# Three small attentions as one stream over (layer, batch) instead of one block per layer

## The edit

The three attentions become one list of 12 pairs of attention and batch, with 256 units in one unrolled loop. Each engine has a table that says at which step of the loop it does which other job. These jobs are the turns of context, x and the normalised rows, the projections of one batch, the value bias, the output projection, the weight splits and the norms; TensorE takes at most one of them in two steps. All use one PSUM bank (7). Within a batch and half the units run over four heads that share one product with the values; its four results land on the four groups of 32 rows where the output projection wants them, and the rows of Wo are loaded in the matching order, so the placing matmuls are gone. The sums' reciprocals are spread by GpSimd and transposed once, in place of a transpose, a copy, a matmul with a selection matrix and a second copy. Scores have four PSUM banks (two before), the mask is multiplied in place in PSUM, and the exponential writes over its input in a ring of six. The value bias is added to the values, and not to the output. The norms' reciprocal roots, the normalising, the low parts and the bias on x are GpSimd's, batch by batch, and were VectorE's, ScalarE's and GpSimd's over all batches at once. The MLP's first half stands at steps 258 to 271 and its second at 278 to 288, between and behind the last jobs of the stream. Its weights are fetched and split while the stream runs. Nothing behind the MLP changes.

```diff
-        unit = [(g, b, j) for g in range(4) for j in range(G) for b in range(B)]
-        last = [(g + 1) * B * G - 1 for g in range(4)]
...
-                            rows = slice(KROWS * j, KROWS * (j + 1))
-                            for qt in range(2):
-                                c = b * S + qt * P
-                                mm = nc.tensor.matmul(PS[:, s % 2, qt * S:(qt + 1) * S], q_st[rows, g, c:c + P],
-                                                      k_st[rows, g, b * S:(b + 1) * S], start=True, stop=True)
-                            mm.then_inc(score_done, 1)
...
-                            if s == last[g] + LV + 5:
-                                t.wait_ge(o_mul, m * 4 + (b0("o_mul") + g + 1))
-                                for b in range(B):
-                                    mm = nc.tensor.matmul(PS[32 * g:32 * g + 32, 4 + b // 2, (b % 2) * S:(b % 2 + 1) * S],
-                                                          ident[:, 32 * b:32 * b + 32], of_sb[:, g % 2, :],
-                                                          start=True, stop=True)
-                                mm.then_inc(o_placed, 1)
...
+    BLK = [(a, b) for a in range(3) for b in range(B)]
+    NBLK = len(BLK)
+    UNIT = [(n, m, k, c) for n, (a, b) in enumerate(BLK) for m in range(2) for k in range(GRP[a]) for c in range(4)]
+    NU = len(UNIT)
+    FIRST = [UNIT.index((n, 0, 0, 0)) for n in range(NBLK)]
+    LAST = [UNIT.index((n, 1, GRP[BLK[n][0]] - 1, 3)) for n in range(NBLK)]
+    NOB = 2 * NBLK
+    OB_FIRST = [UNIT.index((ob // 2, ob % 2, 0, 0)) for ob in range(NOB)]
+    OB_LAST = [UNIT.index((ob // 2, ob % 2, GRP[BLK[ob // 2][0]] - 1, 3)) for ob in range(NOB)]
...
+    def window(u):
+        n, m, k, c = UNIT[u]
+        if HDS[BLK[n][0]] == 8:
+            return PAD + VSTEP * (4 * m + k) - 8 * k
+        return PAD + VSTEP * (8 * m + 4 * k + c) - 16 * k
...
+    LX, LT, LC, LV = 2, 3, 4, 5
+    def evac_on_v(u):
+        return additive(u) and u % 8 in (0, 2, 3, 4, 6)
...
+    MISC = [("c", 0, 0), ("x", 0, 0), ("k", 0, 0), ("q", 0, 0), ("bv", 0, 0), ("v", 0, 0)]
+    N_PRE = len(MISC)
...
+    for ob in range(NOB):
+        e = OB_LAST[ob]
+        for eng, at, what in (("v", 3, "recip"), ("p", 3, "spread"), ("pe", 5, "rx"), ("a", 6, "oc"), ("v", 7, "of"),
+                              ("a", 8, "oh"), ("p", 8, "ol")):
+            put(eng, e + at, what, ob)
...
+    def place(job, s):
+        while s in taken:
+            s += 1
+        taken.update((s, s + 1))
+        slot[job] = s
+        return s
+    def window_free(n):
+        return LAST[n - NVW] + LV + 1 if n >= NVW else 0
+    NORM_AT, WSPLIT_AT = {}, {}
+    s0 = 0
+    for b in range(1, B):
+        for kind in ("c", "x", "k", "q", "v"):
+            s0 = place((kind, 0, b), max(s0, window_free(blk(0, b))) if kind == "v" else s0) + 2
+    WSPLIT_AT[1] = s0 + 2
+    for a in range(3):
+        for b in range(B):
+            so = place(("o", a, b), LAST[blk(a, b)] + 10)
+            NORM_AT[a, b] = so + 2
+            st = place(("h", a + 1, b), so + (12 if a == 0 else 7))
+            if a < 2:
+                sq = place(("q", a + 1, b), st + 4)
+                sk = place(("k", a + 1, b), sq + 2)
+                if b == 0:
+                    place(("bv", a + 1, 0), sk + 1)
+                sv = place(("v", a + 1, b), max(sk + 2, window_free(blk(a + 1, b))))
+        if a == 0:
+            WSPLIT_AT[2] = sv + 2
+    MISC += [j for s, j in sorted((s, j) for j, s in slot.items())]
...
+    for j, s in slot.items():
+        put("pe", s, "misc", j)
+        put("v", s + 1, "evac", j)
+        if j in SI:
+            put("a", s + 2, "split", j)
+            put("p", s + 2, "split", j)
...
+    MLP_W1 = {0: [258, 260, 262, 263, 264, 265, 267, 268], 1: list(range(278, 286))}
+    MLP_W2 = {0: [270, 271], 1: [287, 288]}
...
+            def scores(u):
+                n, m, k, c = UNIT[u]
+                g, rows = stack_rows(u)
+                if m == 0:
+                    t.wait_ge(stack_ld[n % 2][g], 64 * (n // 2 + 1))
+                if u >= 4:
+                    t.wait_ge(max_done, u - 3)
+                else:
+                    t.wait_ge(misc_free, N_PRE)
+                for qt in range(2):
+                    mm = nc.tensor.matmul(PS[:, u % 4, qt * S:(qt + 1) * S], q_st[rows, n % 2, g, m, qt * P:(qt + 1) * P],
+                                          k_st[rows, n % 2, g, m, :], start=True, stop=True)
+                mm.then_inc(score_done, 1)
+            def values(u):
+                n, m, k, _ = UNIT[u]
+                a, b = BLK[n]
+                ob = 2 * n + m
+                if k == 0 and m == 0:
+                    t.wait_ge(misc_free, MI["v", a, b] + 1)
+                if k == 0 and ob >= 1:
+                    t.wait_ge(oc_done, ob)
+                for x in range(u, u + 4):
+                    wait_evac(t, ("t", x))
+                for tt in range(2):
+                    for x in range(u, u + 4):
+                        c = x - u
+                        mm = nc.tensor.matmul(PS[32 * c:32 * c + 32, 6, 0:S],
+                                              v_win[:, n % NVW, tt, window(x):window(x) + 32], pt[:, x % 8, tt * S:(tt + 1) * S],
+                                              start=(k == 0 and tt == 0), stop=(k == GRP[a] - 1 and tt == 1))
+                mm.then_inc(pv_done, 1)
...
+            for s in range(STEPS):
+                if s < NU:
+                    scores(s)
+                i = s - LT
+                if 0 <= i < NU:
+                    w = ("t", i)
+                    take_turn(w)
+                    t.wait_ge(exp_done, i + 1)
+                    for tt in range(2):
+                        for qt in range(2):
+                            mm = nc.tensor.transpose(turn_bank(w)[:, tt * S + qt * P:tt * S + (qt + 1) * P],
+                                                     W[:, i % 6, qt * S + tt * P:qt * S + (tt + 1) * P], ident[:])
+                    mm.then_inc(turn_done, 1)
+                i = s - LV
+                if 0 <= i < NU and i % 4 == 3:
+                    values(i - 3)
+                for w in due["pe"].get(s, ()):
+                    if w[0] == "rx":
+                        ob = w[1]
+                        take_turn(w)
+                        t.wait_ge(spread, ob + 1)
+                        for qt in range(2):
+                            mm = nc.tensor.transpose(turn_bank(w)[:, qt * P:(qt + 1) * P], rspread[:, ob % 2, qt, :], ident[:])
+                        mm.then_inc(turn_done, 1)
+                    elif w[0] == "misc":
+                        misc(w[1])
+                    elif w[0] == "w1":
+                        up(w[1], w[2])
+                    else:
+                        down(w[1], w[2])
...
+                    a_.wait_ge(max_done, i + 1)
+                    col = c * GRP[BLK[n][0]] + k
+                    for qt in range(2):
+                        e = nc.scalar.activation(W[:, i % 6, qt * S:(qt + 1) * S], W[:, i % 6, qt * S:(qt + 1) * S], ACT.Exp,
+                                                 bias=nmax[:, i % 4, qt:qt + 1], scale=-1.0,
+                                                 accum_out=sums[:, ob % 4, qt, col:col + 1])
+                    e.then_inc(exp_done, 1)
+                for w in due["a"].get(s, ()):
+                    if w[0] == "oc":
+                        ob = w[1]
+                        a_.wait_ge(pv_done, (OB_LAST[ob] + 1) // 4)
+                        if ob >= 2:
+                            a_.wait_ge(ol_done, ob - 1)
+                        nc.scalar.activation(of_sb[:, ob % 2, :], PS[:, 6, 0:S], ACT.Copy).then_inc(oc_done, 1)
+                    elif w[0] == "oh":
+                        ob = w[1]
+                        n, m = divmod(ob, 2)
+                        wait_evac(a_, ("rx", ob))
+                        if n >= 2:
+                            a_.wait_ge(misc_full, MI[("o",) + BLK[n - 2]] + 1)
+                        nc.scalar.activation(o_hi[:, n % 2, m, :], of_sb[:, ob % 2, :], ACT.Copy).then_inc(oh_done, 1)
...
+                i = s if additive(s) else s - 1
+                todo = 0 <= i < NU and not (additive(i) and not additive(s))
+                if todo:
+                    n, m, k, c = UNIT[i]
+                    ml = mask_load(*BLK[n])
+                    if i >= 6:
+                        v.wait_ge(turn_done, TI["t", i - 6] + 1)
+                    if i >= 4:
+                        v.wait_ge(exp_done, i - 3)
+                    if additive(i):
+                        v.wait_ge(score_done, i + 1)
+                        if i == FIRST[n]:
+                            v.wait_ge(mask_ld[ml % 2], 16 * (ml // 2 + 1))
+                    else:
+                        v.wait_ge(mul_done, i - NMUL + 1)
+                        if i == FIRST[n]:
+                            v.wait_ge(ma_ready, ml - 3)
+                e = s - LC
```

(221 more changed lines are left out.)

1123 lines of the change are left out of this document (559 added, 564 removed).

## What the kernel has to compute

```python
def layer0(x, ctx, mask, ...):               # 32 query heads of 8, 8 key/value heads
    q = heads(x @ Wq + bq); k = heads(ctx @ Wk + bk); v = heads(ctx @ Wv + bv)
    attn = softmax(q @ k.T / sqrt(8) + mask)
    x = (attn @ v) @ Wo + bo + x
    return layer_norm(x, 1e-6) * gamma + beta

def layer1(x, ctx, ltor_mask, cross_mask, ...):   # 16 heads of 16
    x = x + attention(ln1(x), ln1(x), ltor_mask) @ w_ao + b_ao   # scores*mask - 10000*(1-mask)
    x = x + attention(ln2(x), ctx, cross_mask) @ w_co + b_co
    return x + gelu(ln3(x) @ w1 + b1) @ w2 + b2

def layer2_and_3(x, ctx, ctx, ...):          # 16 heads of 128, 257 keys, twice each
    x = x + cross(ln1(x), ctx); x = x + cross(ln2(x), ctx)
    return x + gelu(ln_mlp(x) @ w_fc1 + b_fc1) @ w_fc2 + b_fc2
```

## The kernel as it stood

| | |
|---|---|
| time, median of 3 | 2219.87 us (2216.6 to 2229.33) |
| the profiled execution's own time | 2239.23 us |
| its span | 2237.4 us |
| TensorE matmul busy | 2017.5 us, 90% |
| VectorE busy | 1450.5 us, 65% |
| ScalarE busy | 1264.6 us, 57% |
| GpSimd busy | 572.5 us, 26% |
| first DMA issue of the large layers' loop | 743.9 us |

### Its profile

One profiled execution on the slowest core, in us unless ns is written; L12 is line 12 of the kernel. 1 busy time (PEld: TensorE's weight loads), 2 busy tenths in 40 slices (PEclk: granted clock), 3 DMA queues, 4 the chain that ended last, 5 costly groups with the idle time before them and its releaser, 6 DMA issues.

```text
span 2237.4 us, 42976 instructions
## 1 busy us (share of the span) xinstructions
PE 2017.5 (90%) x13256; PEld 1669.9 (75%) x13256; DVE 1450.5 (65%) x3765; ACT 1264.6 (57%) x3416; POOL 572.5 (26%) x691
## 2 busy tenths in 40 slices
PE   7989859869887899999899999689999989999977
PEld 5545545546456689999799999578899978899966
DVE  4566668667666566666666666656666666666664
ACT  4567728646653466666466665336666646666631
POOL 2000020012002243334343333214333334333320
PEclk7697977788798899999999999899999999999999
DMA  5110024014101110010010010100100100100000
GB/s 155 39 40 1 1 66 98 19 34 122 37 8 52 55 39 20 19 38 20 19 39 19 19 37 20 45 16 20 39 19 19 38 20 20 38 19 19 24 1 20
DMA packets 58418, 76.54 MB, mean 34 GB/s; under 512 B 6033, under 2 KB 51361, under 8 KB 58274
## 3 DMA queue, kind: packets, MB, share of 16 engines
q1 hardware_dynamic: 58274, 74.83, 11.8%
HBM read 48.59 MB, written 1.05 MB: 22 GB/s over the span
## 4 chain that ended last, share of the span: by engine, by line
PE 55%; DVE 5%; ACT 3%; issue 3%; DVEq 0%; POOL 0%; ACTq 0%
PE PS L1314 16%; PE PS L1330 8%; PE PS L1343 8%; PE PS L1252 7%; PE PS L1227 7%; PE PS L1241 4%; PE PS L847 2%; PE PS L1300 1%; DVE vr_lo L1625 1%; ACT hf L864 1%; ACT vr_hi L1423 1%; DVE gb_lo L888 1%; DVE nmaxb L1657 1%; PE PS L1348 1%; ACT shared L1445 0%
## 5 line engine op out<-in xcount | busy, mean ns | idle before, releaser
L631 ACT ACTIVATE pr<-sm,nmax 128x256 f32<-128x256 f32 x512 | 254.1, 501 | 66.6 <-DVE nmax L702 66.6
L1445 ACT ACTIVATE shared<-PS,nmaxb 128x257 f32<-128x257 f32 x512 | 238.7, 473 | 78.9 <-DVE nmaxb L1657 78.6
L1537 POOL TENSOR_TENSOR shared<-shared,rsb 128x512 f32<-128x512 f32 x256 | 267.0, 1043 | 0.0
L1431 ACT ACTIVATE pT_hi<-PS 128x512 fp32r<-128x512 f32 x256 | 153.2, 599 | 159.3 <-PE PS L1241 158.1
L549 PE MATMUL PS<-ident,pr 128*128 128x128 f32 x1024 | 197.9, 324 | 12.2 <-ACT pr L631 9.7
L1535 POOL TENSOR_TENSOR p_key<-shared,rsb 128x2 f32 (+1 forms) x256 | 49.8, 194 | 555.8 <-DVE rsb L1662 555.8
L1636 DVE TENSOR_TENSOR pT_lo<-PS,pT_hi 128x512 fp32r<-128x512 f32 x256 | 175.1, 684 | 23.0 <-ACT pT_hi L1431 23.0
L1657 DVE TENSOR_REDUCE nmaxb<-PS 128x2 f32<-128x514 f32 x256 | 175.7, 686 | 6.9 <-PE PS L1227 6.7
L536 PE MATMUL PS<-k_st,q_st 32*128 32x256 f32 (+1 forms) x512 | 148.9, 378 | 28.3 <-DVE smul L711 16.6
L549 PEld LDWEIGHTS PS<-ident,pr 128*128 128x128 f32 x1024 | 126.5, 160 | 60.3 <-issue 33.7
L1330 PE MATMUL PS<-pT_hi,vr_hi 128*128 128x256 f32 x512 | 156.2, 305 | 12.7 <-DVE vr_lo L1625 9.7
(11 more groups left out here) (236 smaller groups left out, 6009.2 us busy)
## 6 DMA issues: line engine op xcount, KB each, us to landing
stage_k<-in_wk SPq DMA_DIRECT2D x32, 256.0 KB, 3.5
stage_v<-in_wv SPq DMA_DIRECT2D x32, 256.0 KB, 4.4
stage_q<-in_wq SPq DMA_DIRECT2D x32, 256.0 KB, 4.2
stage_o<-in_wo SPq DMA_DIRECT2D x32, 256.0 KB, 2.8
q_st<-q_hi SPq DMA_DIRECT2D x48, 128.0 KB, 2.6
q_st<-q_lo SPq DMA_DIRECT2D x48, 128.0 KB, 2.6
k_st<-k_hi SPq DMA_DIRECT2D x48, 128.0 KB, 2.7
k_st<-k_lo SPq DMA_DIRECT2D x48, 128.0 KB, 2.7
```

Source lines behind the costliest of these rows:

```text
L631: e = nc.scalar.activation(pr[:, i % 4, qt * S:(qt + 1) * S], sm[:, i % 3, qt * S:(qt + 1) * S], ACT.Exp, bias=nmax[:, i % 4, qt:qt + 1], ...
L1445: e = nc.scalar.activation(pb[:, sl, qt, 0:S + 1], PS[:, 2 * (s % 2) + qt, 0:S + 1], ACT.Exp, bias=nmaxb[:, sl, qt:qt + 1], accum_out=sumb ...
L1537: nc.gpsimd.tensor_tensor(pb[:, sl, :, 0:S], pb[:, sl, :, 0:S], rsb[:, sl, :].unsqueeze(2).to_broadcast([P, 2, S]), ALU.mult).then_inc(nor ...
```

## Timing with the edit

Run time went down by 4.3%.

The changed kernel takes 2125.2 us (median of 4, 2119.76 to 2131.22), and the kernel before took 2218.23 us in the same comparison. The ratio is 0.9574, 95% interval 0.9524 to 0.9624: faster, by 93 us. The profiled execution took 2120.13 us, with a span of 2118.2 us.

The account below looks back on a forecast made before the run. TensorE paces layer 0, no engine is full in the other attentions, and serial work between loops is removed. 27 + 249 + 243 + 55 = 574 us against 742, 168 less; minus 15 for waits, 153: 2220 - 153, about 2067 us, range 2015 to 2130.

Parts of the forecast that it names:

- the serial stretches: Between the loops and at the start and MLP: serial work moves into the stream of units; chance of faster by over 0.5%: 0.95.
- The base of the sum: Small layers of the kernel before: they take the first 742 us of the span, and the rest stays as it is.
- The two gaps between the layers: Stretches where no unit runs, the first from 268 to 337 us: the two cost about 138 us.
- The stream: All units after the change: 249 us for layer 0 and 243 us for the other 128 units, waits taken off separately.
- Layer 0's part: First 128 units of the stream: 1.75 us each plus 25 us of other TensorE jobs, 249 us.
- layer 1's: Last 128 units of the stream: 1.9 us each, ScalarE's 1.6 plus its share of splits and copies, 243 us.
- The 15 us: Whole stream: waits between in-order engines at steps that hold several jobs, about 15 us taken off the gain.
- Its units: Layer 0's 128 units in the new stream: 1.75 us each; before, 1.78 us a unit with TensorE setting the pace.
- The other work in it: Layer 0's part of the stream: TensorE jobs other than the units, 25 us.
- What follows the last unit: End of the small layers: the last norm and what of the MLP isn't hidden, 55 us.
- The strongest way to the other side: Each block's output-to-stack-DMA chain fails to hide: 17 us in each of 11 hand-overs, near 2255 us; slower: 0.03.
- the start: Beginning of the kernel: 27 us to the first unit after the change, where the start added 38 us before.

## Afterwards

### Why the prediction was right about the direction and too high in the gain

The gain comes from the stretches in which the kernel before had drained its engines, and from TensorE work that is gone, and not from cheaper units: an exponential takes 501 ns after and 504 ns before, the mask's product 696 and 688 ns. That the overlap is what carries the change was shown by a run: without it the kernel took 2252.39 us, 127 us more. The removed placing matmuls, put back as a cost, returned 25 of the 93 us. The small layers end at 624 us after. Before, they ended at 744 us in the profile that the prediction used and at 722 us in a second profile of the same kernel, and the large layers' key projections spanned the same time to 0.3 us. Against the second profile, of one execution, the 98 us divide as follows. The middle column is the changed kernel with the overlap undone: no unit runs during the hand-overs.

| stretch | before | overlap undone | after |
|---|---|---|---|
| start to the first unit | 38 | 25 | 25 |
| three loops of units | 208 + 127 + 126 = 461 | 205 + 105 + 118 = 428 | 528, one stream |
| two hand-overs between layers | 68 + 57 = 125 | 130 + 102 = 232 | in the stream |
| last scores to the large layers | 98 | 71 | 71 |
| sum | 722 | 756 | 624 |

- The ends give 40 us: the first unit needs only batch 0, and the MLP's first half and its weights no longer wait for the last norm. No run tested the ends by themselves.
- The loops give 33 us. Each loop before broke off between its two halves, with 12, 14 and 14 us without a score, and placed its outputs with 96 matmuls. A like number of matmuls put back into the changed kernel cost 25 us, though TensorE was busy with them for 60. The break and the placing weren't taken apart in the loops, so how the 33 us divide stays open. All in all TensorE is busy for 531 us in the small layers after, 590 before, where the placing matmuls alone kept it busy for 52.
- Hiding the hand-overs gives 25 us: 125 us in the open became 100 us of longer stream (528 against 428). With the overlap undone and all else kept, the kernel took 2252.39 us, 127 us more than the changed one and 36 more than before. This is the largest single effect that a run showed, and it shows that the change lives by its overlap: its hand-over, batch by batch with the norms on GpSimd, takes 232 us in the open, in the order that was run, where the old one took 125. TensorE waited there 97 us for GpSimd's normalised rows.

Point by point:

**That the serial stretches would move under the units, and the kernel be faster: right.** The time, 2125.2 us, lies near the upper end of the forecast range, and the gain was 93 us where 153 were forecast.

**The base of the sum, 742 us for the small layers: too high by 20 us.** The prediction subtracted its new sum from this. It was read from one profiled execution of 2239.23 us, when the median stood beside it at 2219.87 us, and the gain was then taken from the median. The second profile of the kernel before gave 722 us at a time of 2217.98 us. In the first, the granted clock of TensorE in layer 0's first 114 us was 0.74; in the second it was 0.87 over the same stretch. The lower level held with TensorE busy to about 97 us in the first and to about 63 us in the second. At 45 matmuls in 10 us there against 78 at full speed, that is some 14 of the 20 us, an estimate. The two gaps between the layers, put at 138 us together, took 68 and 57.

**The stream, estimated at 492 us and 15 us for waits: 528 us, too low by 21 us.** Layer 0's part, put at 249 us, took 260, and layer 1's, put at 243, took 268. The 15 us were a guess at waits between in-order engines. The step that failed is that the change's division of work was counted by TensorE's and ScalarE's sums, and GpSimd's queue was left out. TensorE waited 21.8 us for the spread reciprocals, which stand in GpSimd's queue behind a norm, a root, 2.4 us of normalising and 1.3 us of bias. With that one instruction moved to VectorE the kernel took 2107.16 us, 18 us less by the medians and 13 between the profiled executions. So GpSimd's place in the order costs time, but not as the wait of 21.8 us itself: with the wait gone TensorE's other waits grew, 65 us in all where they had been 68, and 7 us came off its busy time at a slightly higher granted clock. That the saving is near the miss of 21 us is also partly luck, for inside layer 0 two terms were off by more and against each other. Its units were priced at 1.75 us, from a stretch at a granted clock of 0.74. With the overlap undone layer 0's loop, the projections of three batches in it, took 205 us at 0.93, 1.60 us a unit. The other work in it was put at 25 us of TensorE; the hand-over's work added 55 us to that loop (260 against 205). The waits of VectorE for GpSimd's norm, 3.3 us each, were no second such loss: with these moved away too, the kernel took 2105.54 us.

**What follows the last unit, 55 us: 71 us.** The MLP stretch before was 97 us with TensorE busy for 71; after, TensorE is busy for 59 of 71 us. The estimate hid more of the MLP than the order allows: half of it waits for the last batches' norm. The last 5.5 us are a wait for GpSimd's split of the large layers' first weights, which stood there before too (5.4 us) and which the estimate left out. No run tested this stretch by itself, so the cause of its 16 us is argued and not shown.

These three and the start, 25 us for 27, give 20 + 21 + 16 - 2 = 55 us, the difference between the forecast 153 us and the 98 us of the two profiles.

**The strongest way to the other side, a batch's chain of output, norm, turn and projection that doesn't hide: not here, but near.** By the step table three other batches' units lie between a batch's end and its next use. With the overlap undone the same chain left the time 36 us above before's.

**More banks for the scores**, which the prediction gave no price, have none that shows: with two in place of four the kernel took 2131.52 us, and the ratio to before was 0.9583 against 0.9574.

### What to carry to other kernels

Hidden work isn't free: hand-overs of 125 us, put under loops that already kept TensorE busy for nine tenths, still lengthened them by 100 us. When a change moves small jobs to the engine that was idle, count that engine's queue in order and ask which of its results another engine waits for; one 0.4 us copy behind a norm, made 24 times, cost 13 to 18 us here. Take the base of a sum from an execution at the median, or scale it, before the gain is taken from the median.

### What the runs showed of the hardware

GpSimd was dearer than VectorE by different factors for different operations. The subtraction that makes a low part, 128x512 with two inputs in SBUF, takes 1.28 us on GpSimd in the changed kernel and 0.69 us on VectorE in the MLP (median of 16). The GPSIMD Engine Reference of the Trainium skill (section 4.1 Engine selection) says about two times for such operations: the trace agrees there. It is not so everywhere: in the large layers, where GpSimd does the same subtraction beside it, VectorE's took 1.25 us (median of 12), as long as GpSimd's. The same section calls operations with one input roughly line-rate. The normalising, 128x256 with one input and two scalars per partition, took 0.34 us on VectorE before (four in 1.38 us; 407 ns for one by itself) and takes 1228 ns on GpSimd after, 3.0 to 3.6 times as much: here the page and the trace differ, and the trace decides.

```profile
292.71 1.38 DVE L173 TENSOR_SCALAR xn<-X,moments,rstd 128x256 f32<-128x256 f32 x4
```
```profile
L935 POOL TENSOR_SCALAR xn<-X,moments,rstd 128x256 f32<-128x256 f32 x24 | 29.3, 1228 | 1.3
```

The granted clock of TensorE was low where it had little to do: 0.58 and 0.60 in the hand-overs of the kernel without overlap, where TensorE was busy for 43 of 130 and 42 of 102 us, and 0.93 and 0.92 in its first two loops. Half of full speed is the lower of the two levels, 1.2 GHz. TensorE: Matmul & The Clock Gate of the Trainium skill (section Part 1: The HAM clock gate) names these two levels and puts the lower one behind idleness; the hand-overs agree. The loops show that idleness isn't all of it. In the first profile of the kernel before, TensorE came to layer 0's loop at the lower level and stayed there from 40 to 90 us while it was busy for nearly all of that time. Two stretches of that loop (columns: from:to, length, then busy time and count of TensorE matmul, its weight loads, VectorE, ScalarE and GpSimd, then granted clock, DMA share, GB/s):

```profile
60.00:70.00 10.00, 10.00 (x45) 6.29 (x45) 5.08 (x21) 5.62 (x21) 0.00 (x0) 0.50 0.09 19
110.00:120.00 10.00, 9.70 (x78) 5.71 (x78) 7.62 (x35) 8.90 (x34) 0.00 (x0) 1.00 0.03 11
```

Both look busy, and one does 45 matmuls where the other does 78. The changed kernel shows the same behind its stalls: after the waits near 123 and 130 us, TensorE was busy for 9.95 of the next 10 us at 0.50. So a gap can cost more than its own length, for the work behind it also runs slower. How much of the gain is the clock's wasn't separated. The page before shows less than 0.9 in its thirteenth and fourteenth slice too, where the small layers end. In the small layers the mean granted clock was 0.85 over 722 us in the second profile of the kernel before, and 0.87 over 624 us after.
